# Attention: the order in which TensorE issues scores, maxima, weighings and sums

**Profile.** How to read it: one execution, slowest core, us unless ns; L and a number is a source line. 1 busy time by engine, 2 the same in 40 slices (tenths; PEclk the granted TensorE clock), 3 DMA queues, 4 the chain that set the end, 5 groups by cost and what they waited for, 6 DMA issues and landing times. The chain is left out here.

```text
span 1644.1 us, 16698 instructions; the slowest of 8 cores (1626.3 to 1644.1 us)
## 1 busy us (share of the span) xinstructions
PE 1145.5 (70%) x6144; PEld 388.9 (24%) x6144; DVE 1047.1 (64%) x1238; ACT 848.8 (52%) x1510; POOL 1107.2 (67%) x519
## 2 busy tenths in 40 slices
PE   2677999999999999999999998858748634000011
PEld 1342222222222222222222221115514212000000
DVE  4447877777777777777778730031636626996666
ACT  1355666766776676666667677711414314221213
POOL 0030776886886886886878889913581875888882
PEclk9888999999999999999999999979878757555555
DMA  8370000000000000000000000007899998765553
GB/s 244 87 150 20 1 1 11 1 1 11 1 1 10 1 1 10 1 0 11 1 1 1 1 1 1 0 1 196 234 298 279 310 263 231 248 179 159 167 159 114
DMA packets 118912, 140.09 MB, mean 85 GB/s; under 512 B 11732, under 2 KB 97838, under 8 KB 117550
## 3 DMA queue, kind: packets, MB, share of 16 engines
q0 software_dynamic: 23040, 75.52, 15.7%
q1 hardware_dynamic: 94494, 62.98, 14.2%
q10 hardware_dynamic: 1296, 0.53, 0.1%
HBM read 92.55 MB, written 46.45 MB: 85 GB/s over the span
## 5 line engine op out<-in xcount | busy, mean ns | idle before, releaser
L494 DVE TENSOR_REDUCE mx<-ps 128x2 f32<-128x1024 f32 (+1 forms) x601 | 554.2, 948 | 174.1 <-PE ps L592 163.7
L536 PE MATMUL ps<-queries,kk 99*128 99x512 f16 x1024 | 339.9, 385 | 20.9 <-ACT probs L460 3.9
L592 PE MATMUL ps<-kk,queries 96*128 96x512 f16 x896 | 294.0, 384 | 41.8 <-DVE mx L494 34.6
L460 ACT ACTIVATE wide<-ps,escale 128x512 f32<-128x512 f32 x344 | 215.8, 687 | 95.8 <-PE ps L536 95.5
L460 ACT ACTIVATE probs<-ps,escale 128x512 f32<-128x512 f32 x344 | 216.0, 688 | 93.1 <-PE ps L536 92.4
L1047 POOL DMA_INDIRECT wide<-tap_tables,widx x144 | 169.3, 1175 | 131.1 <-DMA tap_tables<-spare 45.8
L460 ACT ACTIVATE spare<-ps,escale 128x512 f32<-128x512 f32 x336 | 210.6, 687 | 88.2 <-PE ps L536 87.7
L967 PE MATMUL ps<-wc,kk 128*128 128x128 f32 (+2 forms) x528 | 162.2, 466 | 93.0 <-issue 78.7
L434 POOL TENSOR_TENSOR wide<-wide,spare 128x2048 f32<-128x2048 f32 x45 | 203.9, 4530 | 17.9 <-ACT spare L460 13.4
L434 POOL TENSOR_TENSOR wide<-wide 128x2048 f32<-128x2048 f32 x40 | 181.2, 4530 | 44.2 <-ACT wide L460 40.6
L536 PEld LDWEIGHTS ps<-queries,kk 99*128 99x128 f16 x1024 | 91.6, 97 | 358.6 <-ACT wide L460 79.2
(11 more groups left out here) (162 smaller groups left out, 1359.5 us busy)
## 6 DMA issues: line engine op xcount, KB each, us to landing
tap_tables<-spare SPq DMA_DIRECT2D x98, 256.0 KB
tap_tables<-spare SPq DMA_DIRECT2D x66, 192.0 KB
wide<-in_x SPq DMA_DIRECT2D x4, 1024.0 KB, 12.3
x<-in_x SPq DMA_DIRECT2D x2, 2048.0 KB
qk_parts<-spare SPq DMA_DIRECT2D x16, 256.0 KB
queries<-qk_parts SPq DMA_DIRECT2D x24, 128.0 KB, 2.8
wide<-tap_tables,widx POOLq DMA_INDIRECT x144
out<-kk SPq DMA_DIRECT2D x8, 256.0 KB, 2.2
```

Source lines behind the costliest of these rows:

```text
L460: nc.scalar.activation(probs[at % RING][:, h, :], SB[u % len(SB)], ACT.Exp, scale=escale[:, :]).then_inc(exp_done, 1)
L494: nc.vector.reduce_max(flat[:, m:m + take], ps[:, at_banks[0]:at_banks[0] + take, :], AX.X).then_inc(mx_read, 1)
L536: nc.tensor.matmul(SB[u % len(SB)], kst[0:ROWS, h, jt * P:(jt + 1) * P], qbuf[k % QBUFS][0:ROWS, h, :], start=True, stop=True).then_inc(s_ ...
L592: ins = nc.tensor.matmul(banks[at_banks[b]], qbuf[c % QBUFS][0:3 * DH, h, t * P:(t + 1) * P], kst[0:3 * DH, h, j * NC:(j + 1) * NC], start ...
```

**Timings so far.**

| what | value |
|---|---|
| time, median of 3 runs | 1647.95 us (1642.59 to 1650.25) |
| profiled execution | 1645.87 us, span 1644.1 us (core 5) |
| PE / DVE / ACT / POOL busy, whole span | 1145.5 / 1047.1 / 848.8 / 1107.2 us |
| scores (L536 PE) | x1024, mean 385 ns |
| maxima (L592 PE) | x896, mean 384 ns, 41.8 us idle before them, 34.6 of it behind DVE L494 |
| weighing (L562 PE), sums (L551 PE) | eight instructions each |
| exponential (L460 ACT) | mean 687 ns, 277.1 us idle before them, nearly all behind PE L536 |
| maxima's reduction (L494 DVE) | x601, mean 948 ns, 174.1 us idle before them, 163.7 of it behind PE L592 |
| GpSimd's addition of two tiles (L434 POOL) | mean 4530 ns, 20 in a chunk |

**Computes.**

```python
# layer 0, per sample: n = 64 * 64 = 4096 positions, 4 heads, 32 channels a head
xn   = layernorm(_gn(x)) * gamma + beta
q, k, v = split(einsum('bchw,oc->bohw', xn, w_qkv))
sim  = einsum('bhci,bhcj->bhij', q * SCALE, k)
attn = softmax(sim, axis=-1)
out  = einsum('bhij,bhcj->bhic', attn, v)
x    = x + einsum('bchw,oc->bohw', out, w_out) + b_out
# layer 1: an offset convolution, a bilinear gather of 9 taps a pixel, a product
# with w, a group norm, and x added
```

**Modification.** TensorE's program is laid out in steps ("quarters") of three scores, as many as there are score banks. In a step the first two jobs go ahead of the first two scores, the rest behind the third, and then comes one block: a weighing or a sum, whichever is due first; a second one follows only if it is overdue by six scores. A tile's weighing is due five scores after its last score, a group's sum sixteen. The places of the other jobs and of VectorE's work are converted to steps, and the marks for taking the weighed values, inverting, dividing and projecting lie one to three tiles or groups later.

```diff
-DIRECT, SUM_LAG, WEIGH_LAG = 2, 4, 2
+DIRECT, SUM_LAG, WEIGH_LAG, OVERDUE = 2, 16, 5, 6
-TAKE_AT, DIV_AT, DIV_PARTS = 3, 4, 4
-DIVIDE_GROUP, PROJECT_AT = 2, 13
+TAKE_AT, DIV_AT, DIV_PARTS = 4, 6, 4
+DIVIDE_GROUP, PROJECT_AT = 3, 16
...
+        def plan_blocks():
+            due = [(HEADS * (at + 1) + WEIGH_LAG, 0, "weigh", at) for at in range(ALL)]
+            for k in range(CHUNKS):
+                due += [(HEADS * (k * JT + SUMG * (g + 1)) + SUM_LAG, 1, "group", (k, g)) for g in range(GROUPS)]
+                due += [(HEADS * (k + 1) * JT + WEIGH_LAG, 1 + j, "tile", (k, j)) for j in range(JT - DIRECT, JT)]
+            due.sort(key=lambda b: b[:2])
+            order, here = [], [[] for _ in range(LAST)]
+            for q in range(QUARTERS + 1):
+                now = AT_ONCE * (q + 1)
+                while due and (q == QUARTERS or due[0][0] <= now and (not here[q] or due[0][0] + OVERDUE <= now)):
+                    _, _, kind, i = due.pop(0)
+                    if kind == "weigh":
+                        here[q].append((kind, i))
+                    else:
+                        order.append((i[0], kind, i[1]))
+                        here[q].append(("sum", len(order) - 1))
+            return order, here
...
-                    for at in range(ALL):
-                        todo = jobs_at[at][:]
-                        for h in range(HEADS):
-                            scores(at, h)
-                            for n in todo[:(len(todo) + HEADS - 1 - h) // (HEADS - h)]:
-                                job(n)
-                            todo = todo[(len(todo) + HEADS - 1 - h) // (HEADS - h):]
-                            if h == 1:
-                                column_work(at)
+                    for q in range(QUARTERS):
+                        todo = jobs_at[q]
+                        three = range(AT_ONCE * q, min(AT_ONCE * (q + 1), SCORES))
+                        for i, u in enumerate(three):
+                            if i < AT_ONCE - 1:
+                                for n in todo[i:i + 1]:
+                                    job(n)
+                            scores(u)
+                        for n in todo[min(len(three), AT_ONCE - 1):]:
+                            job(n)
+                        blocks(q)
```

More of the change, by code:

```diff
@@ L316, in build, with quarter, max_due @@
         ALL = CHUNKS * JT
-        def max_due(at):
-            early = JT - LEAD
-            done = MAX_UNITS * (at + 1) // early if at < early else MAX_UNITS + UNITS_A_TILE * (at + 1 - early)
+        SCORES = HEADS * ALL
+        AT_ONCE = len(SB)
+        QUARTERS = -(-SCORES // AT_ONCE)
+        def quarter(at):
+            return -(-HEADS * at // AT_ONCE)
+        LAST = quarter(ALL + STATS_AT) + 1
+        def max_due(q):
+            early, here = HEADS * (JT - LEAD), min(AT_ONCE * (q + 1), SCORES)
+            done = MAX_UNITS * here // early if here < early else MAX_UNITS + UNITS_A_TILE * (here - early) // HEADS
@@ L322, in max_due, with put @@
             return min(done, MAX_UNITS * (CHUNKS - 1))
         def plan_jobs():
-            order, here, turn, made = [], [[] for _ in range(ALL + PROJECT_AT + 1)], 0, 0
-            def put(at, kind, i, wide=False):
+            order, here, turn, made = [], [[] for _ in range(LAST)], 0, 0
+            def put(q, kind, i, wide=False):
                 nonlocal turn
                 order.append((kind, i, (AB if wide else AB[:1]) if turn == 0 else (C_BANK,)))
-                here[at].append(len(order) - 1)
+                here[q].append(len(order) - 1)
@@ L332, in put @@
                 turn = 1 - turn
-            for at in range(ALL + PROJECT_AT + 1):
-                k, jt = divmod(at, JT)
-                while at < ALL and made < max_due(at):
+            negs = [quarter(k * JT + NEG_AT) for k in range(CHUNKS - 1)]
+            projects = [quarter((k + 1) * JT + PROJECT_AT) for k in range(CHUNKS)]
+            for q in range(LAST):
+                while q < QUARTERS and made < max_due(q):
                     left = MAX_UNITS - made % MAX_UNITS
                     take = 2 if turn == 0 and left > 1 else 1
-                    put(at, "max", (made, take), take == 2)
+                    put(q, "max", (made, take), take == 2)
@@ L340, in plan_jobs @@
                     made += take
-                if k < CHUNKS - 1 and jt == NEG_AT:
+                if q in negs:
                     for h in range(HEADS):
-                        put(at, "neg", (k + 1, h))
-                if at >= JT and jt == PROJECT_AT:
+                        put(q, "neg", (negs.index(q) + 1, h))
+                if q in projects:
                     for o in range(CC):
-                        put(at, "project", (k - 1, o))
+                        put(q, "project", (projects.index(q), o))
@@ L361, in last_max @@
             return max(n for n, job in enumerate(jobs) if job[0] == "max" and job[1][0] // MAX_UNITS == c - 1)
[L363 to L375, removed]
+        def plan_blocks():
[14 more added lines that the diff above has]
+                        here[q].append(("sum", len(order) - 1))
             return order, here
-        sums, sums_at = sum_plan()
+        sums, blocks_at = plan_blocks()
         sums_to = [max(n for n, s in enumerate(sums) if s[0] == k) + 1 for k in range(CHUNKS)]
+        weighed_in = [next(q for q in range(LAST) if ("weigh", (k + 1) * JT - 1) in blocks_at[q]) for k in range(CHUNKS)]
         def attend():
@@ L480, in invert, with do_jobs @@
                             ins.then_inc(inverse_ready, 1)
-                    def do_jobs(at):
-                        for n in jobs_at[at]:
+                    def do_jobs(q):
+                        for n in jobs_at[q]:
                             kind, i, at_banks = jobs[n]
@@ L514, in x1_stats, with scores @@
                             nc.vector.bn_stats(st1[:, o, k, :], x1[:, o, k * NC:(k + 1) * NC])
[L516 to L525, removed]
+                    inverts = {quarter((k + 1) * JT + DIV_AT + part): (k, part)
+                               for k in range(CHUNKS) for part in range(DIV_PARTS)}
+                    stats = {quarter((k + 1) * JT + STATS_AT): k for k in range(CHUNKS)}
+                    for q in range(LAST):
+                        if q - 1 in weighed_in:
+                            take_weighed(weighed_in.index(q - 1))
+                        do_jobs(q)
+                        if q in inverts:
+                            invert(*inverts[q])
+                        if q in stats:
+                            x1_stats(stats[q])
                 @block.tensor
                 def _(pe):
-                    def scores(at, h):
-                        u = at * HEADS + h
+                    def scores(u):
+                        at, h = divmod(u, HEADS)
                         k, jt = divmod(at, JT)
@@ L548, in sum_keys @@
                         else:
+                            pe.wait_ge(exp_done, HEADS * (k * JT + i + 1))
                             added = probs[(k * JT + i) % RING]
@@ L557, in weigh @@
                         k, jt = divmod(at, JT)
+                        pe.wait_ge(exp_done, HEADS * (at + 1))
                         if k and jt == 0:
@@ L565, in weigh, with blocks @@
                         ins.then_inc(p_used, 1)
[L567 to L578, removed]
+                    def blocks(q):
+                        for kind, i in blocks_at[q]:
+                            if kind == "weigh":
+                                weigh(i)
+                            else:
+                                sum_keys(i)
                     def job(n):
@@ L603, in job @@
                                              stop=True).then_inc(mx_full, 1)
-                    for at in range(ALL):
-                        todo = jobs_at[at][:]
-                        for h in range(HEADS):
-                            scores(at, h)
-                            for n in todo[:(len(todo) + HEADS - 1 - h) // (HEADS - h)]:
-                                job(n)
-                            todo = todo[(len(todo) + HEADS - 1 - h) // (HEADS - h):]
-                            if h == 1:
-                                column_work(at)
[L614 to L617, removed]
+                    for q in range(QUARTERS):
[9 more added lines that the diff above has]
+                        blocks(q)
+                    for q in range(QUARTERS, LAST):
+                        blocks(q)
+                        for n in jobs_at[q]:
                             job(n)
```

**Predicted.** TensorE's program was taken to bound the stretch with maxima: floor 103.5 us a chunk plus 2.5 of waits, 106 instead of 115.7. Over 219/32 chunks that gains 66 us: 1648 - 66 = 1582, stated as 1580 us, range 1557 to 1612.

**Outcome.** The edit saved 3.1% of the run time.

The changed kernel took 1597.63 us against 1646.86 us, a ratio of 0.969 (95% interval 0.965 to 0.973): 49 us less. Ratios compare only executions in which no die ran some per cent longer at a lower granted clock. Its profiled execution took 1596.79 us, span 1595.0 us (core 3).

A forecast was written before the change was run, and what follows sets the result against it.

The forecast's parts named there:

- TensorE has waits to lose and no other engine fills the stretch: Attention with scores and maxima together: of 115.7 us a chunk some 14 are TensorE's waits; GpSimd is busy only 92.
- The rival: Attention: later sums hold GpSimd's two buffers, stalling it over 2.0 us ten times a chunk; 1664 us, slower given chance 0.03.
- each bank is free when TensorE returns: Attention step of three scores, three maxima, one block: 2.3 us, against ScalarE's 3 x 0.63 and VectorE's about 1.9 us.
- the block of weighing and sum (1.86 us) left ScalarE and VectorE without banks and so made the waits: Attention before the change: this block gives both engines no new banks, then TensorE waits for them, some 14 us a chunk.
- The size: Stretch with maxima: chunk falls from 115.7 to 106 us, a gain of 9.7 us x 219/32 = 66 us.
- the tiles without maxima, the last projection and the convolution keep their time: Last 37 tiles are GpSimd's (111.1 of 120 us busy); they, the projection before and the convolution after stay unchanged.

**Why the prediction was right on the time, and where its steps missed.**

**The main cause.** The gain is the time that TensorE no longer waits for a PSUM bank, most of it for VectorE to reduce the two banks that hold a pair of maxima. In 460 us of the attention TensorE sat idle 18.0 us ahead of its maxima behind VectorE's reductions, and more under the modelled ends of its matmuls: from a score to the next maximum 335 distances added up to 103.6 us, where 335 x 0.22 = 73.7 us is their rate, so 29.9 us were waits. After the change 185 such distances took 41.1 us, 0.4 us over their rate, and the idle time is 0.0. A smaller part is the bank of a score that ScalarE has not emptied yet: from a maximum to the next score 207 distances took 54.4 us, 8.9 over their rate, and 364 take 79.7 us, nothing over it, after the change. Together that was 9.7 us a chunk, 7.5 and 2.2. A chunk of 128 scores went from 115.6 to 108.7 us, 6.9 less, as the sums cost more now that they stand alone. That VectorE's share is the larger is shown from the other side: with TensorE's order left as it was and the reduction cut to half of its columns the kernel took 1589.6 instead of 1643.4 us; with the exponential halved instead it took 1629.1 us instead of 1643.5.

**That TensorE has waits to lose and no other engine fills the stretch: right, but the waits were taken for too many.** 14 us of a chunk of 115.7 were forecast as waits, and 9.7 are found; the other 4 are the program's own (see the size below). GpSimd was forecast at 87% and was at 346.5 of 400 us. The rival, that the later sums would hold GpSimd's two buffers and stall it, did not come about: GpSimd waited 3.8 us in 460 us for sums.

**That each bank is free when TensorE returns: right, in the steady step** of three scores, three maxima and one block. VectorE took 1.88 us for three banks in a step of 2.40 us, as forecast (1.9). In the first chunk it wasn't so: with 4.7 maxima a tile two jobs of pairs fall close together, and halving the reduction in the changed kernel still saves 5.4 us there.

**That the block of weighing and sum (1.86 us) left ScalarE and VectorE without banks and so made the waits: wrong for VectorE's, right for ScalarE's smaller ones.** Of the 29.9 us of waits of maxima only 3.7 stood between a block with a sum and the next block, 1.2 of them behind a weighing with its group's sum. 23.3 us stood behind a lone weighing, where five maxima fell before the next block and the pair of banks was wanted twice. The smaller waits of scores do follow the long block: 24 of their 32 waits, 7.1 us, stood behind a weighing with its group's sum. Moving the sums away from the weighings and leaving the rest took most of these and none of VectorE's (18.0 us of idle time as ever), and the kernel took 1640.5 us, no measurable difference. Steps of three with the sums left behind their weighings gave a ratio of 0.992, because then two steps meet with no block between them and the maximum waits again (17.7 us in 39 waits). Only the two together, which put one block between nearly all turns of the banks, gave 0.969. The parts are worth 0.3%, within the noise, and 0.8% (0.2 to 1.5%) alone and 3.1% together. The later marks for dividing and projecting went with the steps and were not run by themselves.

**The size: 66 us forecast, 49 measured.** The time fell into the stated range, but not because this sum was right. The miss lies in what TensorE's program itself needs: 103.5 us a chunk were forecast, and 2.5 allowed for waits. The distances give more:

- A step takes 2.40 us and not 1.32 + 1.0 = 2.32. A weighing starts 0.31 us after the score ahead of it, where the next score or maximum starts after 0.22. The forecast took the 1.00 us from a weighing's start to the next score, but left out these 0.09 us on the way in: 42 2/3 steps x 0.09 = 3.8 us a chunk. The steps come to 42 2/3 x 2.40 = 102.4 us.
- The 1.33 blocks a chunk that come second in their step take 0.88 us each, 1.2 us.
- At a chunk's border the four small products of the negated maxima cost 2.5 us, as they wait for VectorE's copies, and two projections 2 x 0.86 = 1.7 us: 4.2 us where 3 were put down.

102.4 + 1.2 + 4.2 = 107.8 us against 108.7 measured; of the 0.9 us left some 0.5 are, on average, waits ahead of the first small product and the first projection. Against the 106 us forecast the chunk is 2.7 us longer, over 6.8 chunks 18 us, which is about the difference between 66 and 49. Most of this was in the kernel before too, where the forecast had it down as waits that would go.

**That the tiles without maxima, the last projection and the convolution keep their time: right in the sum only.** The tiles without maxima, put down to GpSimd, got 5 us shorter, the last sums and the division 3 us longer (the last sum now waits 3.35 us for GpSimd instead of 1.51), and the convolution stayed. Why the tiles without maxima got shorter is not shown; it isn't VectorE's load, as with the reduction halved in the old order they took 111.7 us from the last maximum to the last score, like the kernel before (111.8), and 106.3 us after the change.

The Trainium skill, "TensorEngine Tiling (Array Packing)", section "Key Properties", says that a change of tiling mode drains TensorE. Scores and maxima write all 128 columns of the array, weighings and sums 32 at a time. The trace agrees that such a change costs time: 0.09 us more on the way in, and on the way out 1.00 us where a block of the same shape follows after 0.88. No run here changed the shape alone, and the type changes with it (f16 to f32), so that the drain is the reason isn't shown.

**What to carry to other kernels.**

A ring of PSUM banks empties at the reader's rate, so count for each reader how many of its banks TensorE fills between two stretches of other work, and place that work once in every turn of the ring: three banks and 1.88 us of VectorE fitted a turn of 2.40 us, five or six fillings between two blocks did not. Averages don't show this; VectorE was busy 77% here and still held TensorE up. To size such a reordering take the distance from start to start on both sides of a block, the way in and the way out, and don't call waits what is left over before both are in the sum. Cheapening one reader by half in the old order tells which reader holds TensorE up: here 54 us for VectorE and 14 us for ScalarE.

**What the runs showed of the hardware.**

- From a full-width f16 matmul of 512 columns to the next of its kind it is 0.22 us, to a block of eight f32 ones in column bands 0.31 us; such a block takes 0.88 us if another follows and 1.00 us if a full-width one does.
- A wait of TensorE shows only in part as its idle time: the shown idle time of 0.45 us ahead of a maximum was 0.82 - 0.22 = 0.60 us later than its rate, as the matmul ahead is drawn to its modelled end. In 460 us 18.0 us of idle time stood for 29.9 us.
- Halving a reduction's columns took its mean from 946 to 550 ns, and halving an exponential's from 687 to 474 ns, neither to half.
- The stretch behind the last projection, the same steps on every core, took 549 to 563 us on the eight cores of one execution, so a difference of a few us between the slowest cores of two runs says nothing by itself.
